# Five buffers for the expert weight pieces, the choice two units behind the combine, weight loads on SyncE, and the gather ahead of the gates

**Profiler page.** The page is one execution under the profiler, slowest core; times in us unless marked ns, Lnnn a source line. Parts: engine busy times, 40 slices in busy tenths (PEclk is TensorE's granted clock), DMA queues, the critical chain, the costliest instruction groups (busy, mean ns, idle before and its releaser), DMA issues. The chain is left out here.

```text
span 1260.8 us, 24672 instructions
## 1 busy us (share of the span) xinstructions
PE 991.0 (79%) x8380; PEld 717.0 (57%) x8381; DVE 744.6 (59%) x1978; ACT 564.2 (45%) x1106; POOL 462.2 (37%) x353
## 2 busy tenths in 40 slices
PE   6879896966889897389687199999954359999990
PEld 6756564534676676277677156666634336666660
DVE  6844589885487785765553834444445654444446
ACT  4459975746536633567532332332323422332320
POOL 5840348045656441332211134444410137443430
PEclk9989999988989898599895599999985579999995
DMA  7303421212101001743518411111132211111117
GB/s 225 116 27 84 127 52 51 66 57 89 21 1 33 12 12 58 258 162 123 195 51 351 137 43 58 55 53 58 56 102 72 65 43 55 57 52 58 56 44 229
DMA packets 80212, 109.18 MB, mean 87 GB/s; under 512 B 48865, under 2 KB 53569, under 8 KB 78593
## 3 DMA queue, kind: packets, MB, share of 16 engines
q1 hardware_dynamic: 67520, 66.39, 17.6%
q0 software_dynamic: 8256, 22.56, 5.9%
q10 hardware_dynamic: 4352, 19.14, 4.2%
HBM read 68.94 MB, written 39.12 MB: 86 GB/s over the span
## 5 line engine op out<-in xcount | busy, mean ns | idle before, releaser
L1300 POOL DMA_INDIRECT y_d<-e_ys,e_target x86 | 84.9, 987 | 220.5 <-DVE e_ys L1654 216.7
L1483 ACT ACTIVATE e_gt_h<-ps 128x512 f16<-128x512 f32 x86 | 51.3, 597 | 225.7 <-PE ps L1386 225.7
L1376 PE MATMUL ps<-experts_hi,e_xt_h 128*128 x344 | 131.6, 383 | 0.6 <-ACT e_xt_h L1474 0.4
L1376 PE MATMUL ps<-experts_hi,e_xt_l 128*128 x344 | 131.4, 382 | 0.0
L1376 PE MATMUL ps<-experts_lo,e_xt_h 128*128 x344 | 131.4, 382 | 0.0
L1642 DVE SCALAR_TENSOR_TENSOR e_raw<-ps,e_raw 128x512 f32<-128x512 f32 x86 | 59.5, 692 | 107.7 <-PE ps L1376 107.7
L1291 POOL DMA_INDIRECT e_raw<-zn_d,e_token x86 | 84.2, 979 | 96.1 <-DVE e_target L1615 71.7
L1646 DVE TENSOR_TENSOR e_gt_l<-ps,e_gt_h 128x512 f16<-128x512 f32 x86 | 59.5, 692 | 66.4 <-ACT e_gt_h L1483 66.4
L1396 PE MATMUL ps<-experts_hi,e_gt_h 128*128 x344 | 93.8, 273 | 3.1 <-DVE e_gt_l L1646 3.1
L1396 PE MATMUL ps<-experts_lo,e_gt_h 128*128 x344 | 93.8, 273 | 0.0
L1396 PE MATMUL ps<-experts_hi,e_gt_l 128*128 x344 | 93.8, 273 | 0.0
(11 more groups left out here) (258 smaller groups left out, 2898.8 us busy)
## 6 DMA issues: line engine op xcount, KB each, us to landing
g_gram<-experts_dram SPq DMA_DIRECT2D x16, 512.0 KB, 5.8
t_xin<-x_dram SPq DMA_DIRECT2D x8, 864.0 KB, 4.6
experts_hi<-ehi_d ACTq DMA_DIRECT2D x4, 1536.0 KB, 16.4
experts_lo<-elo_d ACTq DMA_DIRECT2D x4, 1536.0 KB, 19.6
gram_d<-g_gsb SPq DMA_DIRECT2D x128, 40.5 KB
g_gram<-gram_d SPq DMA_DIRECT2D x4, 1296.0 KB, 5.7
zn_d<-e_wide SPq DMA_DIRECT2D x16, 288.0 KB, 2.7
e_wide<-y_d SPq DMA_DIRECT2D x8, 576.0 KB, 6.7
```

The costliest lines, as they stand in the source:

```text
L1300: nc.gpsimd.indirect_dma_start(m.y_d, bass.IndirectOffsetOnAxis(ap=target[:, q:q + 1], axis=0), ys[q % 2][:], None).then_inc(scattered[q % ...
L1376: last = nc.tensor.matmul(m.ps[:, 2 * p + c, :], x, w[:, bass.ds(e * (KD * FE) + k * FE, FE)], start=(n == 0), stop=(n == 3 * KD - 1))
L1483: nc.scalar.activation(gt_h[:], m.ps[:, GT, :], ACT.Copy).then_inc(gt_hi, 1)
```

**Old kernel.**

| | before |
|---|---|
| median of 3 runs | 1266.68 us (1264.98 to 1267.69) |
| the profiled execution: its time, its span | 1262.52 us, 1260.8 us |
| PE busy | 991.0 us (79%) |
| DVE busy | 744.6 us (59%) |
| ACT busy | 564.2 us (45%) |
| POOL busy | 462.2 us (37%) |
| the chain that ended last: PE, DVE | 35%, 8% of the span |
| mean DMA rate | 87 GB/s |

**Reference program.**

```python
h = tok(x)                                        # patches @ W_proj + b + pos
h = h + attn(layernorm(h))                        # delta rule, out projection, layernorm, gelu MLP
z = layernorm(h)
for _ in range(2):                                # LOOPS
    z_norm = rmsnorm(z, norm_w)
    scores = softmax(z_norm @ router_w)           # 8 experts
    topk_vals, topk_idx = top_k(scores, 2)
    cw = sum(one_hot(topk_idx) * topk_vals / (sum(topk_vals) + EPS))
    mixed = sum over e of cw[:, e] * (silu(z_norm @ w1[e]) * (z_norm @ w3[e])) @ w2[e]
    z = z + mixed
return h + z
```

**Patch.** Five buffers take the place of three for raw, high and low pieces of expert weights. The raw ones lie in `gram` and in the three `square` tiles, the halves in `w_out`, in the unused tail of the query and key weights, in the first units of `nt_hi` and `nt_lo`, in `wp_lo` and in the tail of `gram`. The pieces of units 4 to 7 are 5, 7, 7 and 5 in place of 7, 7, 7 and 3, and VectorE does 4, 5, 5 and 5 of them ahead of the unit's residual in place of 3 each. The eight loads of the halves go from ScalarE's queue to SyncE's. In the second round the choice of unit u-2 follows the combine of unit u. The gathers wait for the token column alone, the scatters for the target column, and the gates are computed behind the first two row tiles.

```diff
-        e_raw = [whole(gram)[:, 0:PIECE], whole(gram)[:, PIECE:2 * PIECE], whole(square[2])[:, 0:PIECE]]
-        e_high, e_low = ([w[:, c * PIECE:(c + 1) * PIECE] for w in (whole(square[0]).bitcast(F16), whole(square[1]).bitcast(F16), whole(w_out))]
-                         for c in range(2))
-        E_UNITS = {4: (0, 3, 7), 5: (7, 10, 14), 6: (14, 17, 21), 7: (21, 24, 24)}
+        e_raw = [whole(gram)[:, 0:PIECE], whole(gram)[:, PIECE:2 * PIECE]] + [whole(q)[:, 0:PIECE] for q in square]
+        early_hi, early_lo = (t[:, 0:4].rearrange("p u k t -> p (u k t)") for t in (m.nt_hi, m.nt_lo))
+        v_cols = len(GROUPS) * 1024
+        e_half = ([whole(w_out)[:, c * PIECE:(c + 1) * PIECE] for c in range(2)] + [w[:, v_cols:v_cols + PIECE] for w in m.wqk]
+                  + [t[:, c * PIECE:(c + 1) * PIECE] for t in (early_hi, early_lo) for c in range(2)]
+                  + [m.wp_lo[:, 0:PIECE], whole(gram).bitcast(F16)[:, 4 * PIECE:5 * PIECE]])
+        e_high, e_low = e_half[0::2], e_half[1::2]
+        E_UNITS = {4: (0, 4, 5), 5: (5, 10, 12), 6: (12, 17, 19), 7: (19, 24, 24)}
...
             def expert_hi(t):
-                act.wait_ge(e_loaded[t % 3], 16 * (t // 3 + 1))
-                if t >= 3:
-                    act.wait_ge(e_stored[t % 3], 32 * (t // 3))
+                act.wait_ge(e_loaded[t % EB], 16 * (t // EB + 1))
+                if t >= EB:
+                    act.wait_ge(e_stored[t % EB], 32 * (t // EB))
...
             def expert_in(t):
-                if t >= 3:
-                    sp.wait_ge(e_lo, ONE + t - 2)
-                sp.dma_start(e_raw[t % 3], m.experts[t]).then_inc(e_loaded[t % 3], 16)
+                if t >= EB:
+                    sp.wait_ge(e_lo, ONE + t - EB + 1)
+                sp.dma_start(e_raw[t % EB], m.experts[t]).then_inc(e_loaded[t % EB], 16)
...
         @block.sync
         def _(sp):
+            n = PIECES // PARTS
+            for c in range(PARTS):
+                for dst, src in ((m.experts_hi, m.ehi_d), (m.experts_lo, m.elo_d)):
+                    sp.dma_start(dst[:, c * n:(c + 1) * n, :], src[:, c * n:(c + 1) * n, :]).then_inc(w_loaded, 16)
...
                 for q in range(4):
                     gather(q)
+                pool.wait_ge(targets_ready, 1 + stood(targets_ready))
...
-            n = PIECES // PARTS
-            for c in range(PARTS):
-                for dst, src in ((m.experts_hi, m.ehi_d), (m.experts_lo, m.elo_d)):
-                    act.dma_start(dst[:, c * n:(c + 1) * n, :], src[:, c * n:(c + 1) * n, :]).then_inc(w_loaded, 16)
...
-                chain.link(nc.vector.tensor_scalar(empty[:], who[:], 0.0, None, ALU.is_equal))
                 chain.link(nc.vector.tensor_scalar(goes[:], who[:], -float(FIRST_CODE), 0.0, ALU.add, ALU.max))
                 chain.link(nc.vector.tensor_copy(token[:], goes[:]))
-                chain.link(nc.vector.tensor_scalar(token[:], token[:], 1, None, ALU.logical_shift_right))
-
+                nc.vector.tensor_scalar(token[:], token[:], 1, None, ALU.logical_shift_right).then_inc(places_ready, 1)
+
+                chain.link(nc.vector.tensor_scalar(empty[:], who[:], 0.0, None, ALU.is_equal))
                 chain.link(nc.vector.tensor_tensor(empty[:], empty[:], m.spare_row[:], ALU.mult))
                 chain.link(nc.vector.tensor_tensor(goes[:], goes[:], empty[:], ALU.add))
-                nc.vector.tensor_copy(target[:], goes[:]).then_inc(places_ready, 1)
+                nc.vector.tensor_copy(target[:], goes[:]).then_inc(targets_ready, 1)
...
+            def gates(r):
+                stood = since(r)
                 dve.wait_ge(exp_ready, 1 + stood(exp_ready))
                 chain.link(nc.vector.tensor_reduce(total[:], ex[:], AX_X, ALU.add))
...
                 rows_in(0, 0)
                 rows_in(1, 1)
+                gates(r)
                 gated(0, 0)
...
-                    combine(r - 1, 0)
-                    for u in range(1, UNITS):
+                    for u in range(UNITS):
                         combine(r - 1, u)
-                        best(r, u - 1)
+                        if u >= 2:
+                            best(r, u - 2)
                     later_squares(r)
-                    ins = best(r, UNITS - 1)
+                    for u in range(UNITS - 2, UNITS):
+                        ins = best(r, u)
```

More of the change, by code:

```diff
@@ L43 @@
 PIECES = 24
+EB = 5
 PIECE = 3 * E * KD * FE // PIECES
@@ L58 @@
         a_ready a_act a_hi a_lo y_ready y_taken order var_ready root_ready made
-        e_hi e_lo e_loaded0 e_loaded1 e_loaded2 e_stored0 e_stored1 e_stored2""".split(),
+        e_hi e_lo e_loaded0 e_loaded1 e_loaded2 e_loaded3 e_loaded4 e_stored0 e_stored1 e_stored2 e_stored3 e_stored4""".split(),
     "weights": "p_loaded p_hi p_lo s_loaded s_hi pos_loaded consts made x0_lo".split(),
@@ L63 @@
 SEMAPHORES["moe"] = """sq_act sum_ready root_ready zn_ready zt_ready zt_taken logit_ready logit_out shifted exp_ready
-        order picked counted spread_ready spread_used places_ready gathered0 gathered1 gathered2 gathered3 xt_ready xt_hi
+        order picked counted spread_ready spread_used places_ready targets_ready gathered0 gathered1 gathered2 gathered3 xt_ready xt_hi
         xt_lo up1_ready up3_ready silu_ready g_ready gt_ready gt_hi gt_lo y_ready y_taken scattered0 scattered1 back0 back1 back2 back3
@@ L383, in phase_attend @@
      a_ready, a_act, a_hi, a_lo, y_ready, y_taken, mix_order, var_ready, root_ready, made, e_hi, e_lo, *e_sems) = m.sems["mix"]
-    e_loaded, e_stored = e_sems[0:3], e_sems[3:6]
+    e_loaded, e_stored = e_sems[0:EB], e_sems[EB:2 * EB]
     m.var_ready, m.root_ready = var_ready, root_ready
@@ L743, in expert_hi @@
                         half = slice(None), slice(k * FE, k * FE + FE)
-                        last = nc.scalar.activation(e_high[t % 3][half], e_raw[t % 3][half], ACT.Copy, scale=m.norm_ws[:, k:k + 1])
+                        last = nc.scalar.activation(e_high[t % EB][half], e_raw[t % EB][half], ACT.Copy, scale=m.norm_ws[:, k:k + 1])
                 else:
-                    last = nc.scalar.activation(e_high[t % 3], e_raw[t % 3], ACT.Copy, scale=WS)
+                    last = nc.scalar.activation(e_high[t % EB], e_raw[t % EB], ACT.Copy, scale=WS)
                 last.then_inc(e_hi, 1)
@@ L1039, in expert_lo @@
                         half = slice(None), slice(k * FE, k * FE + FE)
-                        last = nc.vector.scalar_tensor_tensor(e_low[t % 3][half], e_raw[t % 3][half], m.norm_ws[:, k:k + 1], e_high[t % 3][half],
+                        last = nc.vector.scalar_tensor_tensor(e_low[t % EB][half], e_raw[t % EB][half], m.norm_ws[:, k:k + 1], e_high[t % EB][half],
                                                               ALU.mult, ALU.subtract)
                 else:
-                    last = nc.vector.scalar_tensor_tensor(e_low[t % 3], e_raw[t % 3], WS, e_high[t % 3], ALU.mult, ALU.subtract)
+                    last = nc.vector.scalar_tensor_tensor(e_low[t % EB], e_raw[t % EB], WS, e_high[t % EB], ALU.mult, ALU.subtract)
                 last.then_inc(e_lo, 1)
@@ L1144, in expert_in @@
             def expert_in(t):
-                if t >= 3:
-                    sp.wait_ge(e_lo, ONE + t - 2)
-                sp.dma_start(e_raw[t % 3], m.experts[t]).then_inc(e_loaded[t % 3], 16)
+                if t >= EB:
+                    sp.wait_ge(e_lo, ONE + t - EB + 1)
+                sp.dma_start(e_raw[t % EB], m.experts[t]).then_inc(e_loaded[t % EB], 16)
             def expert_out(t):
                 sp.wait_ge(e_lo, ONE + t + 1)
-                sp.dma_start(m.ehi_d[:, t, :], e_high[t % 3]).then_inc(e_stored[t % 3], 16)
-                sp.dma_start(m.elo_d[:, t, :], e_low[t % 3]).then_inc(e_stored[t % 3], 16)
-            for t in range(3):
+                sp.dma_start(m.ehi_d[:, t, :], e_high[t % EB]).then_inc(e_stored[t % EB], 16)
+                sp.dma_start(m.elo_d[:, t, :], e_low[t % EB]).then_inc(e_stored[t % EB], 16)
+            for t in range(EB):
                 expert_in(t)
@@ L1158, in _ @@
                     expert_out(t)
-                    if t + 3 < PIECES:
-                        expert_in(t + 3)
+                    if t + EB < PIECES:
+                        expert_in(t + EB)
                 if u + 2 < UNITS:
                     load_unit(u + 2)
-            for p in range(3):
-                sp.wait_ge(e_stored[p], 32 * (PIECES // 3))
+            for p in range(EB):
+                sp.wait_ge(e_stored[p], 32 * len(range(p, PIECES, EB)))
 SLOT_US = 1.9
@@ L1187, in phase_moe @@
         (sq_act, sum_ready, root_ready, zn_ready, zt_ready, zt_taken, logit_ready, logit_out, shifted, exp_ready, order, picked, counted,
-         spread_ready, spread_used, places_ready, gathered0, gathered1, gathered2, gathered3, xt_ready, xt_hi, xt_lo,
+         spread_ready, spread_used, places_ready, targets_ready, gathered0, gathered1, gathered2, gathered3, xt_ready, xt_hi, xt_lo,
```

(2 more changed lines are left out.)

**Forecast.** The largest stall was taken to be the ring between the expert rounds, with VectorE's own work, about 3.3 us a unit, then setting the pace. Gains of 21 + 3 + 2.6 + 6 = 32.6 us gave 1234 us, range 1225 to 1243.

**Effect.** New time over old: 0.9715, so faster.

| | before | after |
|---|---|---|
| median | 1265.83 us (4 runs, 1262.07 to 1267.69) | 1225.55 us (4 runs, 1224.04 to 1229.61) |
| ratio after / before | | 0.9715, 95% interval 0.9689 to 0.9741 |
| the profiled execution: time, span | 1262.52 us, 1260.8 us | 1226.0 us, 1224.2 us |

The account below looks back on a forecast made before the run.

Parts of the forecast that it names:

- The ring between the rounds: Between the two expert rounds: choosing two units behind removes six or seven VectorE waits of 3.31 us, about 21 us.
- The expert pieces in the attention: Attention units 4 to 7: five buffers take away most of TensorE's 37.5 us wait for the heads; 6 us net.
- The split of the pieces: Attention unit 7: five pieces ahead of its residual instead of three, costing some 2 us more.
- The gather and the gates: Start of each expert round: gather about 0.9 us earlier, gates partly hidden under first matmuls; 1.5 us a round, 3 us.
- The weight loads: Before the expert rounds: eight weight issues hold ScalarE from 665.84 to 669.83; 2.6 us of that come free.
- The way to a slower end: In the expert loops TensorE keeps the lower clock ten more tiles a round: 40 us, 1274 us; slower end given 0.02.

**Why the prediction held in its sum, and where its terms were off.**

The kernel took 1225.55 us, where 1234 us were forecast and 1225 to 1243 us given as the range: faster, as forecast, but only 0.55 us inside the edge. That it lies inside at all owes something to luck, since terms that were too small and too large partly made up for each other. The main cause of the gain is the choice two units behind the combine. Alone it took the kernel from 1262.37 to 1244.14 us (ratio 0.9863). The second is the number of buffers for the expert pieces: five in place of three, with the new split, alone gave 1249.48 us against 1262.37 (0.9906).

- **The ring between the rounds.** The forecast: VectorE waits 3.31 us a unit for logits that TensorE makes only behind the next unit's transposes; asking for older ones removes six or seven waits, 21 us, and VectorE's own 3.3 us a unit then set the pace. Right. The stretch from the first combine to the routing fell from 51.0 to 31.2 us, 19.8 us, and a turn now takes 3.4 us. All seven waits went, 23.2 us; a wait of 0.81 us for the first logits is left, and the tail has a new one of 3.74 us, for ScalarE's squares of the last unit, where 0.90 us were waited before. The kernel with this part alone gained 17 us (14 to 21); in its trace another 1.3 us are lost at the next tile, where the lower granted clock lasted longer (5.31 us for twelve matmuls in place of 4.01).
- **The expert pieces in the attention.** The forecast: more buffers take most of ScalarE's 35.4 us of waiting for loads away, but VectorE's low halves, at 0.84 us each, become the limit at once, so units 4 to 7 give 5 + 1 + 2 - 2 = 6 us. The mechanism is right and the size failed. Measured on VectorE, the units gave 5.5, 2.7 and 4.5 us, and unit 7 took 1.5 us back at TensorE, 11.2 us in all; from ScalarE's first piece to the last gelu the traces give 12.5 us. Two things were mis-sized. The 0.84 us came from the mean of a group in which two of 22 instructions had taken 1.2 and 2.3 us: undisturbed, one takes 0.75 us, and the two of a piece follow those of the last piece by 1.33 us, not 1.68. And VectorE's own waits for the high halves inside the units, which were in the trace before (1.04, 1.73 and 1.33 us in unit 6 alone), were left out of the sum. The 35.4 us were also misread: 19.26 of them stand in front of the very first piece, and with more buffers 19.05 us stand there still. TensorE's wait for the heads fell from 37.5 to 25.2 us.
- **The split of the pieces.** The forecast counted 2 us lost for five pieces ahead of unit 7's residual, and did not ask what the split was worth elsewhere. It is worth nothing that can be told: with five buffers the old split is as fast (1249.02 us against 1249.48). With three buffers the new split costs 15 us (1277.55 us against 1262.37), since the fourth and fifth piece of each unit then wait for their loads with the residual behind them.
- **The gather and the gates.** The forecast: 1.5 us a round, 3 us in all, with a warning that the gates would only partly hide. Wrong in size. Alone, asking for the rows earlier and moving the gates behind them made no difference that can be told (0.9995, interval 0.9976 to 1.0014). Its trace shows 0.4 us a round against the trace before, and 0.7 us against the mean of the six kernels without this part. The first up-projection did start 1.4 to 1.8 us earlier behind the routing, but more of its matmuls ran at the lower clock, and in the second round of the whole change the gates, which end at 989.37 us, held the first gated product, whose matmuls were done by 988.9. The step that failed is the one that took an earlier start of a chain for an earlier end of it.
- **The weight loads.** The forecast: 2.6 us. Measured: 2.7 us at the first copy, 0.9973 for the kernel. The Trainium skill, in "DMA: Bandwidth & Descriptors", section "Issuing engines are not separate DMA queues", says that issuing from several engines only saves the sequencer's time. The traces agree: the loads land 16.5 and 20.4 us (medians of the high and the low halves) after their issue from SyncE, and took 16.4 and 19.6 us from ScalarE, so all that was won is ScalarE's 4.0 us of issuing, less the 1.3 us of TensorE's transposes beneath them.
- **The way to a slower end.** The forecast's 1274 us, from a granted clock that stays low for ten more tiles a round, did not come: in round 1 all of the first twelve matmuls ran at the lower level, where seven had before, and everything behind them was at the full one. Its price of 2 us a tile had no row behind it, and no run here held the lower clock through a tile.

Measured by the traces the sum is 19.8 + 12.5 + 2.7 + 0.9 = 35.9 us, against 32.6 us forecast. The two errors, 6 us too little and 2 us too much, partly hid each other. The loops and the end of the kernel gave 0.4 and 1.3 us of it back, and 2.5 us between the two profiled executions stand before any line that differs, and are drift: 36.6 us between the spans.

**What to carry to other kernels.**

When engines hand a unit round in a ring, look in the program order for the first wait on something that is issued only behind the next unit; asking one unit later removed 3.3 us a turn here, for one new wait of 3.7 us at the tail. Buffers that rotate and the number of items ahead of the critical instruction belong together: price a split of the work only with the buffer count it will run on (the same split cost 15 us with three buffers and nothing that can be told with five). Take the price of an instruction from an undisturbed stretch of the timeline, not from a group's mean, and count the waits of the engine that you expect to be next.

**What the runs showed of the hardware.**

**The earlier start went with slower matmuls.** The granted clock is at 0.50 of full speed, 1.2 GHz, in the whole stretch of routing (693 to 726 us and 990 to 1023 us before), and rises to the upper level, 2.4 GHz, some time into the first tile. The twelve matmuls of the first up-projection took 4.26 us in round 1 and 4.01 us in round 2 before, 5.28 and 4.77 us after. With the early gather and the late gates alone they took 5.3 us in either round. So of four first tiles that start 1.4 to 1.8 us earlier, three had all twelve matmuls at the lower level and one had nine. Of the twelve first tiles that start at the old distance (six kernels, two rounds), ten had five to nine there, but one had eleven and one all twelve (5.31 us, with the choice alone). The earlier start goes with more slow matmuls, but it is not the only thing that moves them. TensorE's timeline of the kernel after, round 1: matmuls 0.43 us apart, then, in the next products, 0.22 us apart.

```profile
710.84 0.63 PE L1386 MATMUL ps<-experts_hi,e_xt_l 128*128 x1
711.26 0.60 PE L1386 MATMUL ps<-experts_lo,e_xt_h 128*128 x1
712.75 0.66 PE L1396 MATMUL ps<-ident,e_raw 128*128 128x128 f32 x4 [0.89 <-DVE e_raw L1651]
...
713.46 0.38 PE L1386 MATMUL ps<-experts_hi,e_xt_h 128*128 x1
713.68 0.38 PE L1386 MATMUL ps<-experts_hi,e_xt_l 128*128 x1
```

The Trainium skill, in "TensorE: Matmul & The Clock Gate", section "What's actually happening", says that the number of matmuls at the lower clock varies from run to run of the same kernel. The traces here are in line with it: with no line of the expert phase changed, the third tile's transposes stood 17.37 us behind `e_past` in the kernel with the five buffers and 16.84 us in the one with the five buffers and the old split.

**VectorE and GpSimd were slower beside each other.** Two low halves of a piece take 1.41 us on VectorE, from the start of the first to the end of the second, when GpSimd is idle. Where they ran beside GpSimd's residual sums, two of them took 3.42 us before and 2.95 us after:

```profile
516.10 3.42 DVE L1040 SCALAR_TENSOR_TENSOR g_square<-g_gram,norm_ws,g_square 128x512 f16<-128x512 f32 x2 [1.01 <-ACT g_square L744]
```

In the kernel with five buffers and the old split it went the other way, as GpSimd's timeline there shows. The same sum of 96x768 had taken 2.85 us before, and takes 1.81 us where VectorE works no pieces:

```profile
514.97 6.82 POOL L805 TENSOR_TENSOR h<-h,pos 96x768 f32<-96x768 f32 x1 [1.45 <-DVE bproj L999]
```

VectorE's timeline of that kernel beside it: four pieces back to back, at full pace.

```profile
514.74 1.40 DVE L1045 SCALAR_TENSOR_TENSOR nt_lo<-g_square,norm_ws,nt_lo 128x512 f16<-128x512 f32 x2
...
518.72 1.41 DVE L1045 SCALAR_TENSOR_TENSOR wall_lo<-g_gram,norm_ws,wall_hi 128x512 f16<-128x512 f32 x2
520.04 1.54 DVE L973 SCALAR_TENSOR_TENSOR g_ot_l<-ps,g_ot_h 128x288 f16<-128x288 f32 x4
```

The Trainium skill, in "SBUF — State Buffer", section "SBUF: two separate sides", says that a VectorE instruction with two SBUF inputs and a GpSimd instruction that reads SBUF share a pair of ports, and that the one which starts first has it for the whole instruction while the other is blocked. These numbers are in line with the blocking; no run here took one of the two away to prove it.

**The same code drifts.** ScalarE's first expert piece stood at 499.77 to 504.43 us in the eight traces of this case, although no instruction in front of it differs. A gain is better read as the distance between two events of one stage than from the span.
